# ScalarE makes every third selection matrix instead of every fourth in a graph layer's segment sum

### What is the reference?

```python
h = jnp.maximum(_layernorm(x, axis=-1), 0.0)
hr = jnp.einsum('nd,rdo->rno', h, weight_relation)       # 32 products per node
msg = hr[edge_type, src] * edge_weight[:, None]
out = jax.ops.segment_sum(msg, dst, num_segments=3125) + h @ root
return x + out
```

### What does the change do?

`ACT_EVERY` goes from 4 to 3. `act_cols` were the columns 3, 7, ..., 415 (104 of them) and are now 3, 6, ..., 414 (138); VectorE has 278 selections in place of 312. Buffers, tiles and all other instructions are the same.

```diff
-ACT_EVERY, ACT_AHEAD = 4, 3
+ACT_EVERY, ACT_AHEAD = 3, 3
...
 act_cols = list(range(EARLY + ACT_AHEAD, COLS, ACT_EVERY))
 dve_cols = [c for c in range(COLS) if c not in act_cols]
```

### What does the profiler show before the change?

One profiled execution on the slowest core, in us unless ns is written; L12 is line 12 of the kernel. 1 busy time (PEld: TensorE's weight loads), 2 busy tenths in 40 slices (PEclk: granted clock), 3 DMA queues, 4 the chain that ended last, 5 costly groups with the idle time before them and its releaser, 6 DMA issues.

```text
span 645.4 us, 9222 instructions
## 1 busy us (share of the span) xinstructions
PE 586.3 (91%) x2770; PEld 466.6 (72%) x2770; DVE 549.5 (85%) x1191; ACT 436.3 (68%) x765; POOL 419.4 (65%) x433
## 2 busy tenths in 40 slices
PE   4799999999997999999999998999989979988974
PEld 2677766677865778888889877777767767777742
DVE  5778999779953999999999999999999976666663
ACT  2378777766676867666767988788788855555542
POOL 4100057777752777777777777777777777777772
PEclk9999999999997999999999999999999975655565
DMA  9256899999995221222112122221221222222221
GB/s 245 86 237 246 333 354 376 371 370 347 347 380 204 54 51 52 51 52 55 50 49 50 51 55 53 67 53 50 71 53 50 71 51 52 69 55 53 53 69 41
DMA packets 39158, 86.75 MB, mean 134 GB/s; under 512 B 8634, under 2 KB 19240, under 8 KB 39108
## 3 DMA queue, kind: packets, MB, share of 16 engines
q1 hardware_dynamic: 25332, 58.32, 23.6%
q0 software_dynamic: 13312, 27.29, 16.7%
q10 hardware_dynamic: 464, 0.54, 0.3%
HBM read 32.09 MB, written 54.03 MB: 133 GB/s over the span
## 4 chain that ended last, share of the span: by engine, by line
POOL 27%; issue 25%; PE 24%; DMA 18%; DVE 3%; ACT 2%; POOLq 1%; ACTq 0%
POOL ring L437 27%; DMA ring<-table,ring_idx 15%; PE psum L703 7%; PE psum L705 6%; PE psum L704 6%; DMA table<-stage 2%; ACT stage L563 2%; DVE ring L858 1%; PE psum L662 1%; PE psum L671 1%; DMA ring<-in_edge_type 1%; PE psum L719 0%; PE psum L718 0%; PE psum L717 0%; PE psum L654 0%
## 5 line engine op out<-in xcount | busy, mean ns | idle before, releaser
L437 POOL DMA_INDIRECT ring<-table,ring_idx x416 | 408.2, 981 | 177.7 <-issue 114.6
L1085 DVE TENSOR_SCALAR sel<-iota,src_abs 128x558 fp32r<-128x558 uint16 (+35 forms) x312 | 291.7, 935 | 5.6 <-issue 5.5
L752 PE MATMUL psum<-sel,m_hi 128*128 128x512 f32 (+41 forms) x731 | 203.1, 373 | 33.6 <-DVE m_lo L1073 27.3
L752 PEld LDWEIGHTS psum<-sel,m_hi 128*128 128x128 f32 x731 | 125.0, 209 | 90.8 <-DVE m_lo L1073 82.5
L752 PE MATMUL psum<-sel,m_lo 128*128 128x512 f32 (+41 forms) x731 | 184.3, 347 | 0.0
L584 ACT ACTIVATE m_hi<-ring,wgt 128x128 fp32r<-128x128 f32 x416 | 137.0, 389 | 61.8 <-DMA ring<-table,ring_idx 58.2
L1073 DVE SCALAR_TENSOR_TENSOR m_lo<-ring,wgt,m_hi 128x128 fp32r<-128x128 f32 x416 | 134.3, 341 | 41.1 <-ACT m_hi L584 40.9
L563 ACT ACTIVATE stage<-psum,rstd 128x1024 f32<-128x1024 f32 x100 | 111.5, 1117 | 50.7 <-PE psum L705 46.1
L752 PEld LDWEIGHTS psum<-sel,m_lo 128*128 128x128 f32 x731 | 133.4, 213 | 8.5
L595 ACT ACTIVATE stage<-iota,src_abs 128x558 f32<-128x558 uint16 (+33 forms) x104 | 91.2, 877 | 67.1 <-PE psum L752 67.0
L598 ACT ACTIVATE w_hi<-stage,one 128x558 fp32r<-128x558 f32 (+33 forms) x104 | 91.7, 881 | 3.4
(11 more groups left out here) (115 smaller groups left out, 294.0 us busy)
## 6 DMA issues: line engine op xcount, KB each, us to landing
table<-stage SPq DMA_DIRECT2D x100, 512.0 KB, 4.2
ring<-table,ring_idx POOLq DMA_INDIRECT x416
ring<-in_L_gnn_weight_relation SPq DMA_DIRECT2D x4, 512.0 KB, 7.1
x_sb<-in_x SPq DMA_DIRECT2D x3, 512.0 KB, 7.9
out<-x_sb SPq DMA_DIRECT2D x6, 256.0 KB
limit<-limits ACTq DMA_DIRECT2D x1, 208.0 KB, 7.4
ring<-in_src SPq DMA_DIRECT2D x1, 192.0 KB
ring<-in_dst SPq DMA_DIRECT2D x1, 192.0 KB
```

Of the source, the lines that this page charges most:

```text
L437: nc.gpsimd.indirect_dma_start(out=rows[:, s, :], out_offset=None, in_=from_rows, in_offset=bass.IndirectOffsetOnAxis(ap=ring_idx[:, s:s + ...
L752: last = nc.tensor.matmul(acc[:, a:e], part[:, c % MRING, :], chosen[:, a - lo:e - lo], start=False, stop=False, skip_group_check=True)
L1085: return nc.vector.tensor_scalar(sel[:, slot, 0:hi - lo].rearrange("p (t c) -> p t c", c=third), some, src_abs[:, c:c + 1], None, ALU.is_e ...
```

### What were the times without the change?

| | |
|---|---|
| median of 3 runs | 649.21 us (646.46 to 649.9) |
| profiled execution, its own time | 647.51 us |
| span of the profiled execution | 645.4 us |
| TensorE (PE) busy | 586.3 us, 91% |
| VectorE (DVE) busy | 549.5 us, 85% |
| ScalarE (ACT) busy | 436.3 us, 68% |
| GpSimd (POOL) busy | 419.4 us, 65% |

### What was predicted before the run?

The prediction took GpSimd's gathers to pace the kernel once the products are stored, so only shorter gathers could help: 649.2 - 0.8 = 648.4 us, between 645 and 651, with chance 0.76 of staying within 0.5%.

### Faster or slower?

The edit saved 1.1% of the run time.

With every third selection on ScalarE the kernel takes 639.12 us (median of 16 runs, 636.79 to 645.8), the kernel before in the same comparison 646.65 us (median of 16, 645.13 to 651.73). The ratio is 0.9892, with a 95% interval of 0.9864 to 0.9921: faster by 1.1%, 7.5 us, and outside the range that was given.

The account below looks back on a forecast made before the run.

Parts of the forecast that it names:

- The gathers set the end; the 32 us taken from VectorE don't count by themselves: From 210 to 540 us GpSimd's gathers set the pace; the 34 selections VectorE loses, 32 us, lie off that path.
- ScalarE has the room: ScalarE, busy 436.3 of 645.4 us, has room for the 34 moved selections, 60 us more work.
- VectorE and TensorE will catch up with the gathers earlier: Both had caught up by 540 us; after the change they would do so earlier and only wait longer for rows.
- What VectorE's load adds to the gathers is 7.0 us, of which 11% comes back: From 210 to 540 us gathers exceed 0.946 us each by 7.0 us; 11% fewer VectorE selections return 0.8 us.
- The way to a slower end, gathers stopped for want of row indices: From 210 to 300 us ScalarE slows columns, VectorE renews indices late: some 8 us, 657 us; over 0.5% slower: 0.09.

### Why was the prediction wrong: right about what paces the kernel, wrong about what slows it?

**The main cause.** The kernel is paced by GpSimd's row gathers, and the change made them shorter: 400.0 us busy in place of 408.2 us for the same 416, 8.1 us less between the first gather after the table is stored and the last one, against 7.5 us less in the median time. A gather that starts while VectorE is forming `m_lo`, the remainder of the weighted rows, can be held until that is done; the long ones end 0.82 us after it, and there were 37 over 1.06 us (after the first 78) before and 4 after. The change cut them not by taking selections from VectorE but by making ScalarE, which now has more to do, late with `m_hi`, the operand of `m_lo`, so that `m_lo` no longer had it long in advance. Gathers met an `m_lo` as often as before (52 times, 45 before); they no longer waited for it. Two runs show it from both sides. With all selections where they were before, and ScalarE only made to wait with `m_hi` until VectorE had finished the earlier columns' selections, the kernel took 638.95 us beside 645.85 us. With the selections moved as in the change, but ScalarE's part of them cut to a third so that `m_hi` is early again, it took 645.09 us.

**The gathers set the end; the 32 us taken from VectorE don't count by themselves.** Right. GpSimd had no other pauses than its usual 0.3 us before and after, and cutting VectorE's selections to a third of their width, 140.5 us in place of 291.7 us, brought 0.6%, less than the change.

**ScalarE has the room.** Right only on the average. From 400 to 500 us it was busy for 95.10 of 100 us after the change, 81.70 before, and from 210 to 500 us VectorE waited 13.7 us for `m_hi`, where before it had not waited for it at all. The prediction took this room as a reason for no effect; its being used up was the effect.

**VectorE and TensorE will catch up with the gathers earlier.** Wrong, they caught up later. The `m_lo` of column 320 started 3.9 us after the end of its gather before and 12.7 us after the change; from column 340 on it is 2.3 to 4.2 us in both. From 500 to 540 us VectorE was busy for 36.30 us, before for 33.00 us. It cost nothing, since the gathers set the end.

**What VectorE's load adds to the gathers is 7.0 us, of which 11% comes back.** This step failed. The 7.0 us was what 259 gathers from 210 to 540 us took over 0.946 us each; three of them were counted twice, as they cross from one stage into the next, and with the 256 that begin there it is 9.7 us. That is the smaller fault. The larger is that this pot was shared out by the number of selections, and selections add next to nothing: with all 312 of them whole and `m_lo` formed for 16 of 128 features alone, the mean gather was 0.946 or 0.947 us throughout, the gathers took 398.2 us in place of 408.2 us and the kernel 635.08 us. Nearly the whole pot hung on one short instruction, `m_lo`, 0.34 us long, and on its timing, which the change altered without touching it. The time thus fell by 7.5 us and not by 0.8 us. The trace before could have told it: the single long gathers beside VectorE's instructions, instead of their mean. Apart from this step, the forecast of 648.4 us started from 649.2 us, the median of three runs, where 16 runs gave 646.65 us; that is 2.6 of the 9.3 us by which it missed.

**The way to a slower end, gathers stopped for want of row indices.** It didn't come: two such waits, 0.6 us in all.

**By the Trainium skill.** The page "SBUF — State Buffer" of the Trainium skill, section "Who interferes with whom", says that a VectorE instruction with two inputs in SBUF contends with a GpSimd instruction that reads SBUF, and that one with a single input outside the two-port modes doesn't. The trace agrees: `m_lo` reads the gathered rows and `m_hi` and held gathers by up to 0.5 us (1.46 us in place of 0.94 us), while gathers wholly beside a selection took 0.95 us at most; that the selection is outside the two-port modes no run shows. The same page of the Trainium skill, section "SBUF: two separate sides", says that whichever of the two starts first holds the shared ports for its whole instruction. The trace agrees where `m_lo` held them: the gather ended 0.82 us after it. Where the gather was first it doesn't: after the change 213 of the 416 `m_lo` began and ended inside a gather's 0.94 us, in a median of 0.344 us, and the longest `m_lo` of all took 0.418 us.

**What stays open.** Why an early operand matters is not shown. In the kernel before, an `m_lo` that followed directly on a selection, its operand long there, held up gathers even when the gather's record began up to 43 ns ahead of its own; after the change gathers that began as close, or up to 94 ns later, went ahead. Nor is it the whole rule: over the kernel before, the one after and the three variants with whole `m_lo`, 67 of 95 gathers that met an `m_lo` with an early operand (ready over 0.1 us ahead of the instruction before it) took over 1.06 us, and 19 of the 138 others. How the two engines settle this inside the chip no trace tells. Chance in the alignment may have a part: the times after the change go from 636.79 to 645.8 us, and the run with VectorE's selections cut from 637.87 to 646.89 us.

### What carries over to other kernels?

Where GpSimd's gathers pace a kernel, look at the distribution of their durations, not at the mean: a median of 0.944 us with 37 outliers of up to 1.46 us points at collisions, and the instruction whose end lies a fixed time before theirs is the one to shorten or move. Here that would be `m_lo`; shortened to 16 features, which leaves out most of the remainder and so only bounds the gain, it is worth more (1.8%) than all that was had by moving selections (1.1%). Work moved between engines can pay through the timing that it shifts on a third, so a bystander's duration has to be forecast from what it collides with, and the gain checked with a run that has the timing without the move.

### What did the hardware show that was not expected?

- A gather held up by `m_lo` ended 0.81 to 0.83 us after it, whether that held it up by 0.1 us or by 0.5 us, with a free gather at 0.944 us.
- One wait added to ScalarE, and no work moved, made the kernel faster by 1.2% (ratio 0.9878; medians 638.95 and 645.85 us): an operand that comes just in time was better than one that comes early.
- An `m_lo` for 16 features took 0.228 us where one for 128 took 0.341 us: an eighth of the work in two thirds of the time.
